# A fused attention and expert kernel: the maxima of batches 0 and 1 subtracted on DVE, one exponential for four heads, and new orders on four engines

## The chip, the cores and the metric

The kernel runs on all 8 cores of one Trainium2 chip. Each core takes 4 of the 32 batch entries and shares nothing with the others. The metric is the device time of the slowest core in microseconds (us); a run's profile shows one execution, on the slowest of its cores.

## What is computed

The reference, cut to what matters:

```python
x = x + tanh(g_xattn) * xattn(layernorm(x), ctx)      # x (32, 256, 256), ctx (32, 77, 128)
x = x + tanh(g_ffn) * ffn(layernorm(x))
# xattn: 16 heads of 16; q = x Wq + bq, k = ctx Wk + bk, v = ctx Wv + bv
attn = softmax(q k^T / 4)                             # 256 x 77 for each head
out = (attn v) Wo + bo
# ffn: a shared expert (256 wide) and 8 experts (128 wide), each silu(x Wg) * (x Wu) Wd,
# the experts weighted by the two largest router probabilities of each token
```

## The kernel before

**Tiles.** A batch entry has 256 tokens: two tiles (t) of 128 partitions. The scores of a batch come in 8 steps s: step s has t = s // 4 and 4 of the 16 heads, so 4 x 77 = 308 columns (HALF) of one of the two PSUM banks of `ps_s` (bank s % 2). `scores(b, s)` (L357) is two matmuls with the queries `qs` as weights and the keys `kbd`, which POOL spreads block-diagonally for four heads in `keys_spread` (L943). `maxima(b, s)` (L733) on DVE writes the negated maxima of the four heads to `mx`. `exps(b, s)` (L578) on ACT then makes four exponentials of 77 columns from PSUM into `pr`, each with its head's negated maximum as bias. The bank is free when they are done: `scores(b, s + 2)` waits for that on the semaphore `a_exp`. `turn_p` (L368) transposes the probabilities in three pieces a tile, `probs_out` copies them to SBUF (piece 0 on ACT, 1 and 2 on DVE), `attend` (L388) multiplies them by the values, `normalise` (L750) on DVE divides by the sums, and `turn_o`, `attended_out`, `out_proj` (L410) and `residual` (L762) give the first output. `norm2_stats`, POOL's `inv_std2`, ACT's `norm2`, `turn_x2`, `x2_hi` and `x2_lo` (L781) give the input of the experts as a sum of two fp32r halves.

**Experts.** The work of a batch on the experts is 10 chunks m of 128 hidden columns: `gate_up(b, m)` (L448) is 12 matmuls of 256 columns, `gate_tanh` (ACT), `gate` (DVE or POOL) and `hidden` (DVE, L832) give the product, POOL's `weighted` multiplies it by the token's coefficient, `hidden_hi` (ACT) and `hidden_lo` (POOL) split it in two halves, and `down(b, m)` (L477) is 6 matmuls. `gate_up` of chunk n waits until `hidden` of chunk n - 2 has emptied its PSUM bank (`f_h`). `route` (L432), `top2` and `coefs` (DVE, L786 and L810), `turn_coefs` and `coefs_out` give the coefficients, which the DMA queue writes to DRAM and loads again spread over all partitions (`spread_coefs`, L265). The weights come in six pieces by DMA; `weights_hi(n)` on ACT and `weights_lo(n)` on DVE (piece 0) or POOL (1 to 5) split each in halves.

**Order.** Each engine runs a list of such calls written out by hand, in its own order, and waits on semaphores: PE's list starts at L498, ACT's at L658, DVE's at L878, POOL's at L980. An engine that waits holds everything behind it in its list. The lists of the attention of one batch are mixed with those of the experts of the batch before. The start is common: PE multiplies zeros (`keep_warm`), DVE and POOL normalise the first batch, and SP's queue loads inputs in the order x of batch 0, constants, context, wk, wv, wq, bo, x of batch 1, wo, wr and three pieces of the experts' weights; then it waits for the values, writes them block-diagonally in 12 transfers (`spread_values`, L234), and loads the rest.

## Time and profile before

| | us |
|---|---|
| median of 3 runs (177.54 to 177.72) | 177.66 |
| span of the profiled execution, slowest core (core 3) | 175.6 |
| spans of the 8 cores | 172.0 to 175.6 |
| PE, DVE, ACT, POOL busy in the span | 163.1, 97.0, 99.9, 110.8 |
| matmuls on PE | 1238 |

The span runs from the first to the last instruction of that core; the median of the runs is 2.06 us above it. A PE that is busy is not a PE at its peak, since matmuls overlap and their records run into each other. "Idle before" a group is the time in which the engine stood still just ahead of its instructions, and the arrow names what released it. A DMA issue has a time from issue to landing.

### The profile page before, as it was taken

The page shows a single profiled execution, that of the slowest core. Times are in us where ns is not written, and L with a number is a line of the kernel's source. Part 1 is how long each engine was busy: PE and PEld are TensorE (multiplying, and loading weights), DVE is VectorE, ACT ScalarE, POOL GpSimd, SP SyncE. Part 2 cuts the span into 40 slices and gives each one's busy share as a digit, 9 for nine tenths or more (in the row PEclk, how much of TensorE's full clock was granted, in tenths as well). Part 3 has the DMA queues.
Part 4 walks back from the last instruction along what each step waited for, and adds up shares of the span by engine and source line. Part 5 has one row for each costly group of instructions (what it writes and reads, how often), then busy time and mean ns, then how long its engine had stood idle before and what let it go on. Part 6 is the DMA issues. An engine that isn't in the chain of part 4 may idle for free.

```text
span 175.6 us, 3693 instructions; the slowest of 8 cores (172.0 to 175.6 us)
## 1 busy us (share of the span) xinstructions
PE 163.1 (93%) x1238; PEld 153.6 (87%) x1238; DVE 97.0 (55%) x298; ACT 99.9 (57%) x298; POOL 110.8 (63%) x142
## 2 busy tenths in 40 slices
...
DMA packets 6109, 12.11 MB, mean 69 GB/s; under 512 B 709, under 2 KB 3916, under 8 KB 5580
## 3 DMA queue, kind: packets, MB, share of 16 engines
q1 hardware_dynamic: 6092, 11.89, 21.5%
...
## 4 chain that ended last, share of the span: by engine, by line
PE 71%; ACT 8%; DMA 8%; DVE 7%; issue 3%; SPq 1%; POOL 0%; DVEq 0%; ACTq 0%; POOLq 0%
PE ps_gu L466 30%; PE ps_d L490 13%; PE ps_c L397 7%; ACT pr L585 4%; DMA ffn_whole<-coef_scratch 4%; PE ps_c L416 3%; DMA wk<-in_wk 3%; PE ps_s L365 3%; PE ps_c L384 2%; PE ps_a L336 2%; PE ps_s L490 2%; PE ps_b L384 2%; ACT qs L575 1%; PE ps_s L344 1%; DVE wg L858 1%
## 5 line engine op out<-in xcount | busy, mean ns | idle before, releaser
L972 POOL TENSOR_TENSOR h<-hf,h 128x256 fp32r<-128x256 f32 x38 | 27.8, 736 | 15.3 <-ACT h L638 15.0
L466 PE MATMUL ps_gu<-x2T,wg 128*128 128x256 f32 x240 | 36.5, 287 | 0.3 <-issue 0.3
L466 PE MATMUL ps_gu<-x2T,wu 128*128 128x256 f32 x240 | 35.3, 282 | 0.0
L585 ACT ACTIVATE pr<-ps_s,mx 128x77 f32<-128x77 f32 x128 | 30.8, 338 | 6.9 <-DVE mx L737 6.5
L466 PEld LDWEIGHTS ps_gu<-x2T,wg 128*128 128x128 f32 x240 | 31.4, 189 | 0.6 <-issue 0.5
L466 PEld LDWEIGHTS ps_gu<-x2T,wu 128*128 128x128 f32 x240 | 31.6, 188 | 0.0
L490 PE MATMUL ps_d<-wd,h 128*128 128x256 f32 x210 | 31.5, 286 | 0.0
L967 POOL TENSOR_TENSOR hf<-hf,ffn_whole 128x256 f32<-128x256 f32 x32 | 23.3, 736 | 9.4 <-DVE hf L838 6.4
L623 ACT ACTIVATE ffn_whole<-ps_gu 128x256 f32<-128x256 f32 x31 | 11.9, 385 | 29.6 <-PE ps_gu L466 29.6
L490 PEld LDWEIGHTS ps_d<-wd,h 128*128 128x128 f32 x210 | 27.6, 189 | 0.1
L950 POOL TENSOR_TENSOR kbd<-kt,consts 128x616 fp32r<-128x616 f32 x16 | 19.5, 1221 | 11.4 <-DVE kt L721 7.3
L830 DVE SCALAR_TENSOR_TENSOR ffn_whole<-ffn_whole,ps_gu 128x256 f32<-128x256 f32 x31 | 13.0, 420 | 21.1 <-ACT ffn_whole L623 21.0
L838 DVE TENSOR_TENSOR hf<-ps_gu,ffn_whole 128x256 f32<-128x256 f32 x40 | 16.9, 423 | 11.6 <-POOL ffn_whole L959 9.8
L397 PE MATMUL ps_c<-vbd,pT 128*128 128x136 f32 (+1 forms) x160 | 20.1, 279 | 1.5 <-DVE pT L747 1.5
L397 PEld LDWEIGHTS ps_c<-vbd,pT 128*128 128x128 f32 (+1 forms) x160 | 19.2, 189 | 2.0 <-DVE pT L747 2.0
L638 ACT CAST h<-hf 128x256 fp32r<-128x256 f32 x40 | 16.0, 404 | 5.7 <-PE ps_s L490 2.4
L737 DVE TENSOR_REDUCE mx<-ps_s 128x4 f32<-128x308 f32 x32 | 15.1, 473 | 7.4 <-PE ps_s L365 6.9
L365 PE MATMUL ps_s<-kbd,qs 128*128 128x308 f32 x64 | 15.6, 336 | 2.3 <-ACT pr L585 1.5
L959 POOL TENSOR_TENSOR ffn_whole<-ffn_whole 128x256 f32<-128x256 f32 x9 | 6.6, 730 | 13.1 <-ACT ffn_whole L628 12.9
L365 PEld LDWEIGHTS ps_s<-kbd,qs 128*128 128x128 f32 x64 | 9.8, 189 | 4.9 <-DVE qs L730 3.1
L730 DVE SCALAR_TENSOR_TENSOR qs<-ps_a,consts,qs 64x256 fp32r<-64x256 f32 x16 | 7.7, 483 | 6.8 <-ACT qs L575 6.3
L575 ACT ACTIVATE qs<-ps_a,consts 64x256 fp32r<-64x256 f32 x16 | 7.5, 468 | 3.6 <-PE ps_a L336 3.3
...
## 6 DMA issues: line engine op xcount, KB each, us to landing
...
x<-in_x SPq DMA_DIRECT2D x4, 256.0 KB, 3.1
out<-x SPq DMA_DIRECT2D x3, 256.0 KB, 2.2
wk<-in_wk SPq DMA_DIRECT2D x1, 256.0 KB, 5.4
wq<-in_wq SPq DMA_DIRECT2D x1, 256.0 KB, 5.5
```

The costliest lines, as they stand in the source:

```text
L365: last = mm(ps_s[:, s % 2, 0:HALF], qs[:, g, t * P:(t + 1) * P], kbd[:, n, g], start=(n == 0), stop=(n == 1))
L397: last = mm(ps_c[:, m * VW:(m + 1) * VW], pT[0:rows, t, at], vbd[0:rows, i, :, m, b], start=(i == 0), stop=(i == NB - 1))
L466: last = mm(ps_gu[:, n_ch % 2, at:at + S], w2[:, w, k, c * P:(c + 1) * P], x2T[:, b % 2, a, k], start=(n == 0), stop=(n == 3 * KD - 1))
L490: last = mm(d_cols(b, t), h2[:, n_ch % HBUF, a, t * P:(t + 1) * P], wd[:, w, column_of(b, m)], start=(m == 0 and n == 0 and (t == 0 or b = ...
L585: last = nc.scalar.activation(pr[:, t, m, at:at + LK], ps_s[:, s % 2, j * LK:(j + 1) * LK], ACT.Exp, bias=mx[:, s, j:j + 1])
L638: nc.scalar.copy(h2[:, n_ch % HBUF, 0], hf[:, n_ch % HBUF]).then_inc(f_hhi, 1)
L737: V.tensor_reduce(mx[:, s], ps_s[:, s % 2, 0:HALF].rearrange("p (j k) -> p j k", j=HPS), AX.X, ALU.max, negate=True).then_inc(a_mx, 1)
L830: V.scalar_tensor_tensor(sg[:, c], th[:, c], 1.0, ps_gu[:, c, 0:S], ALU.add, ALU.mult).then_inc(f_sg_dve, 1)
L838: V.tensor_tensor(hf[:, n_ch % HBUF], ps_gu[:, c, S:2 * S], sg[:, c], ALU.mult).then_inc(f_h, 1)
L950: G.tensor_tensor(kbd[:, :, g].rearrange("p n (j k) -> p n j k", j=HG), kt[:, b, :, g].unsqueeze(2).broadcast_to([P, 2, HG, LK]), key_mask ...
L967: G.tensor_tensor(v, v, coef_rows[b % 2][:, column_of(b, m) - NSH], ALU.mult).then_inc(f_hc, 1)
L972: G.tensor_tensor(h2[:, n_ch % HBUF, 1], hf[:, n_ch % HBUF], f32(h2[:, n_ch % HBUF, 0]), ALU.subtract).then_inc(f_hlo, 1)
```

## The change

In batches 0 and 1 (`shifted_on_dve`) a new function `shifted(b, s)` on DVE adds the four negated maxima, broadcast over the 77 columns of their heads, to the 308 scores in PSUM and writes the sums to `pr` in SBUF. `exps(b, s)` is there one exponential of 308 columns on ACT, from `pr` to `pr`. A PSUM bank of scores is then free when `shifted` is done (semaphore `a_sub`), and `emptied(b, s)` gives the semaphore and the count to wait for. Batches 2 and 3 keep four exponentials of 77 columns with the maxima as bias. The lists of PE, ACT, DVE and POOL are written in new orders from start to end. What is computed is the same, with the same matmuls, and SP's list is unchanged.

```diff
+def shifted_on_dve(b):
+    return b < 2
...
+        def emptied(b, s):
+
+            n = NSTEP * b + s + 1
+            on_dve = sum(shifted_on_dve(k // NSTEP) for k in range(n))
+            return (a_sub, on_dve) if shifted_on_dve(b) else (a_exp, n)
...
                 if b > 0 or s > 1:
-                    pe.wait_ge(a_exp, NSTEP * b + s - 1)
+                    pe.wait_ge(*emptied(*divmod(NSTEP * b + s - 2, NSTEP)))
...
-            keep_warm(42); keys(0); keys(1); keys(2); turn_x(0); values(0); values(1); queries(0); keys(3)
-            scores(0, 0); scores(0, 1); bias_through_wo(); scores(0, 2); scores(0, 3); turn_p(0, 0, 0); turn_x(1)
-            scores(0, 4); turn_p(0, 0, 1); scores(0, 5); turn_p(0, 0, 2); queries(1); scores(0, 6); scores(0, 7)
-            attend(0, 0); scores(1, 0); turn_p(0, 1, 0); turn_p(0, 1, 1); turn_p(0, 1, 2); scores(1, 1)
-            attend(0, 1); scores(1, 2); turn_o(0); scores(1, 3); out_proj(0); scores(1, 4); turn_p(1, 0, 0)
-            scores(1, 5); turn_p(1, 0, 1); turn_p(1, 0, 2); attend(1, 0); turn_x2(0); scores(1, 6); scores(1, 7)
-            turn_p(1, 1, 0); gate_up(0, 0); gate_up(0, 1); turn_p(1, 1, 1); turn_p(1, 1, 2); route(0)
-            gate_up(0, 2); attend(1, 1); turn_coefs(0); down(0, 0); turn_x(2); gate_up(0, 3); queries(2)
...
+            keep_warm(42); turn_x(0); keys(0); queries(0); values(0); values(1); keys(1); keys(2); scores(0, 0)
+            keys(3); scores(0, 1); scores(0, 2); turn_x(1); scores(0, 3); turn_p(0, 0, 0); bias_through_wo()
+            scores(0, 4); scores(0, 5); turn_p(0, 0, 1); turn_p(0, 0, 2); queries(1); scores(0, 6); scores(0, 7)
+            attend(0, 0); scores(1, 0); turn_p(0, 1, 0); turn_p(0, 1, 1); turn_p(0, 1, 2); scores(1, 1); attend(0, 1)
+            scores(1, 2); turn_o(0); scores(1, 3); scores(1, 4); out_proj(0); scores(1, 5); turn_p(1, 0, 0)
+            scores(1, 6); turn_p(1, 0, 1); turn_p(1, 0, 2); attend(1, 0); turn_x2(0); scores(1, 7); turn_p(1, 1, 0)
+            route(0); gate_up(0, 0); gate_up(0, 1); turn_coefs(0); gate_up(0, 2); turn_x(2); gate_up(0, 3)
+            turn_p(1, 1, 1); queries(2); down(0, 0); turn_p(1, 1, 2); gate_up(0, 4); attend(1, 1); scores(2, 0)
+            scores(2, 1); gate_up(0, 5); gate_up(0, 6); turn_o(1); scores(2, 2); down(0, 1); down(0, 2); out_proj(1)
...
             def exps(b, s):
                 t, m, h = s // (2 * KD), s // 2 % KD, s % 2
+                if shifted_on_dve(b):
+                    act.wait_ge(*emptied(b, s))
+                    own = pr[:, t, m, h * HALF:(h + 1) * HALF]
+                    nc.scalar.activation(own, own, ACT.Exp).then_inc(a_exp, 1)
+                    return
...
-            norm(0); keys_hi(0); keys_hi(1); keys_hi(2); values_out(0); values_out(1); queries_hi(0, 0)
-            gains_tanh(); queries_hi(0, 1); wr_hi(); keys_hi(3); queries_hi(0, 2); queries_hi(0, 3); exps(0, 0)
-            exps(0, 1); norm(1); exps(0, 2); exps(0, 3); probs_out(0, 0); exps(0, 4); exps(0, 5); weights_hi(0)
+            norm(0); keys_hi(0); queries_hi(0, 0); queries_hi(0, 1); values_out(0); queries_hi(0, 2); values_out(1)
+            queries_hi(0, 3); keys_hi(1); keys_hi(2); wr_hi(); keys_hi(3); gains_tanh(); norm(1); exps(0, 0)
+            exps(0, 1); exps(0, 2); probs_out(0, 0); exps(0, 3); weights_hi(0); weights_hi(1); exps(0, 4); exps(0, 5)
             queries_hi(1, 0); exps(0, 6); queries_hi(1, 1); queries_hi(1, 2); bias_gained_out(); exps(0, 7)
-            probs_out(0, 1); weights_hi(1); queries_hi(1, 3); weights_hi(2); exps(1, 0); exps(1, 1); norm(2)
-            attended_out(0); exps(1, 2); exps(1, 3); weights_hi(3); probs_out(1, 0); weights_hi(4); exps(1, 4)
-            norm2(0); exps(1, 5); x2_hi(0); exps(1, 6); exps(1, 7); probs_out(1, 1); gate_tanh(0, 0)
-            gate_tanh(0, 1); gate_tanh(0, 2); route_exp(0); hidden_hi(0, 0); weights_hi(5); hidden_hi(0, 1)
-            coefs_out(0); gate_tanh(0, 3); queries_hi(2, 0); queries_hi(2, 1); queries_hi(2, 2); attended_out(1)
...
+            probs_out(0, 1); weights_hi(2); queries_hi(1, 3); exps(1, 0); weights_hi(3); attended_out(0); exps(1, 1)
+            weights_hi(4); exps(1, 2); exps(1, 3); probs_out(1, 0); weights_hi(5); norm(2); norm2(0); exps(1, 4)
+            exps(1, 5); x2_hi(0); route_exp(0); gate_tanh(0, 0); gate_tanh(0, 1); exps(1, 6); coefs_out(0)
+            hidden_hi(0, 0); probs_out(1, 1); gate_tanh(0, 2); exps(1, 7); hidden_hi(0, 1); norm(3); gate_tanh(0, 3)
+            queries_hi(2, 0); queries_hi(2, 1); gate_tanh(0, 4); hidden_hi(0, 2); exps(2, 0); queries_hi(2, 2)
+            hidden_hi(0, 3); attended_out(1); gate_tanh(0, 5); exps(2, 1); hidden_hi(0, 4); queries_hi(2, 3)
...
+            def shifted(b, s):
+                t, m, h = s // (2 * KD), s // 2 % KD, s % 2
+                dve.wait_ge(a_mx, NSTEP * b + s + 1)
+                if b > 0:
+                    dve.wait_ge(a_pTp, TPB * 3 * (b - 1) + 3 * (t + 1))
+                V.tensor_tensor(pr[:, t, m, h * HALF:(h + 1) * HALF].rearrange("p (j k) -> p j k", j=HPS),
+                                ps_s[:, s % 2, 0:HALF].rearrange("p (j k) -> p j k", j=HPS),
+                                mx[:, s].unsqueeze(2).broadcast_to([P, HPS, LK]), ALU.add).then_inc(a_sub, 1)
...
-            norm_stats(0); keys_lo(0); bv_spread(); x_out(0); keys_lo(1); ones(); norm_stats(1); keys_lo(2)
-            queries_lo(0, 0); queries_lo(0, 1); maxima(0, 0); keys_lo(3); maxima(0, 1); queries_lo(0, 2)
-            queries_lo(0, 3); maxima(0, 2); maxima(0, 3); x_out(1); maxima(0, 4); maxima(0, 5); probs_out(0, 0, 1)
-            probs_out(0, 0, 2); maxima(0, 6); maxima(0, 7); queries_lo(1, 0); bias_gained(); norm_stats(2)
-            normalise(0, 0); maxima(1, 0); queries_lo(1, 1); probs_out(0, 1, 1); probs_out(0, 1, 2)
-            queries_lo(1, 2); weights_lo(0); maxima(1, 1); normalise(0, 1); queries_lo(1, 3); maxima(1, 2)
-            maxima(1, 3); residual(0); norm2_stats(0); probs_out(1, 0, 1); probs_out(1, 0, 2); maxima(1, 4)
-            norm_stats(3); maxima(1, 5); maxima(1, 6); x2_lo(0); maxima(1, 7); normalise(1, 0); gate(0, 0)
-            hidden(0, 0); probs_out(1, 1, 1); gate(0, 1); probs_out(1, 1, 2); top2(0); coefs(0); gate(0, 2)
-            hidden(0, 1); normalise(1, 1); x_out(2); hidden(0, 2); queries_lo(2, 0); queries_lo(2, 1)
...
+            norm_stats(0); x_out(0); keys_lo(0); norm_stats(1); queries_lo(0, 0); queries_lo(0, 1); queries_lo(0, 2)
+            ones(); queries_lo(0, 3); keys_lo(1); maxima(0, 0); keys_lo(2); bv_spread(); shifted(0, 0); keys_lo(3)
+            maxima(0, 1); shifted(0, 1); maxima(0, 2); shifted(0, 2); maxima(0, 3); shifted(0, 3); x_out(1)
+            maxima(0, 4); maxima(0, 5); probs_out(0, 0, 1); shifted(0, 4); shifted(0, 5); probs_out(0, 0, 2)
+            maxima(0, 6); shifted(0, 6); maxima(0, 7); queries_lo(1, 0); bias_gained(); shifted(0, 7); normalise(0, 0)
+            queries_lo(1, 1); maxima(1, 0); probs_out(0, 1, 1); probs_out(0, 1, 2); shifted(1, 0); maxima(1, 1)
+            queries_lo(1, 2); queries_lo(1, 3); shifted(1, 1); normalise(0, 1); maxima(1, 2); shifted(1, 2)
+            norm_stats(2); maxima(1, 3); maxima(1, 4); shifted(1, 3); shifted(1, 4); residual(0); norm2_stats(0)
+            probs_out(1, 0, 1); probs_out(1, 0, 2); maxima(1, 5); shifted(1, 5); maxima(1, 6); weights_lo(0)
+            shifted(1, 6); x2_lo(0); maxima(1, 7); normalise(1, 0); top2(0); coefs(0); gate(0, 0); hidden(0, 0)
+            norm_stats(3); gate(0, 1); hidden(0, 1); shifted(1, 7); x_out(2); gate(0, 2); probs_out(1, 1, 1)
+            hidden(0, 2); probs_out(1, 1, 2); queries_lo(2, 0); gate(0, 4); queries_lo(2, 1); hidden(0, 3)
...
-            values_zero(); inv_std1(0); keys_spread(0, 0); keys_spread(0, 1); inv_std1(1); keys_spread(0, 2)
-            keys_spread(0, 3); keys_spread(1, 0); keys_spread(1, 1); keys_spread(1, 2); biased(0); inv_std1(2)
-            keys_spread(1, 3); weights_lo(1); weights_lo(2); keys_spread(2, 0); inv_std2(0); biased(1)
-            weights_lo(3); keys_spread(2, 1); wr_lo(); weights_lo(4); keys_spread(2, 2); keys_spread(2, 3)
-            hidden_lo(0, 0); gate(0, 3); inv_std1(3); hidden_lo(0, 1); weighted(0, 2); weighted(0, 3)
...
+            inv_std1(0); values_zero(); keys_spread(0, 0); inv_std1(1); keys_spread(0, 1); keys_spread(0, 2)
+            keys_spread(0, 3); keys_spread(1, 0); wr_lo(); keys_spread(1, 1); keys_spread(1, 2); weights_lo(1)
+            biased(0); biased(1); keys_spread(1, 3); weights_lo(2); keys_spread(2, 0); inv_std1(2); inv_std2(0)
+            weights_lo(3); hidden_lo(0, 0); inv_std1(3); weights_lo(4); gate(0, 3); keys_spread(2, 1); weighted(0, 2)
+            weighted(0, 3); hidden_lo(0, 1); keys_spread(2, 2); hidden_lo(0, 2); keys_spread(2, 3); hidden_lo(0, 3)
...
```

## Rows read from the trace of the kernel before

**Rows 1.** The page: busy us, share of the span and instructions by engine.
```profile
PE 163.1 (93%) x1238; PEld 153.6 (87%) x1238; DVE 97.0 (55%) x298; ACT 99.9 (57%) x298; POOL 110.8 (63%) x142
```

**Rows 2.** Windows: stretch, length, each engine's busy us, granted clock, DMA share, GB/s.
```profile
21.56:47.21 25.65, 21.53 (x146) 18.17 (x144) 18.54 (x47) 24.02 (x71) 20.54 (x18) 1.00 0.33 105
47.21:59.10 11.89, 11.34 (x94) 10.97 (x95) 8.74 (x33) 5.29 (x15) 7.59 (x7) 1.00 0.01 2
...
66.11:172.44 106.33, 106.11 (x873) 105.03 (x872) 56.59 (x182) 54.89 (x172) 67.94 (x95) 1.00 0.12 39
```

**Rows 3.** Waits of PE: for whom, us in total, times, longest.
```profile
PE ps_s L365 <- ACT pr L585: 1.5, 4, 0.8
```

**Rows 4.** The chain that ended last: start, us, what.
```profile
7.69 2.39 PE ps_s L344 x4
...
11.97 1.71 PE ps_b L354 x4
13.67 0.89 PE ps_c L354 x4
14.56 1.74 PE ps_a L336 x8
```

**Rows 5.** Timeline to 27 us: start, duration, engine, line, operation.
```profile
0.74 4.63 POOL L941 MEMSET vbd<- 128x5440 f32 x1 [0.29 <-POOLq L1040]
...
3.15 0.43 SPq L253 DMA_DIRECT2D wq<-in_wq  x1
...
4.38 0.15 DVE L710 BATCH_NORM_AGGREGATE mv<-stats 128x2 f32<-128x6 f32 x1
...
6.84 1.09 ACT L551 ACTIVATE xh<-x,shift,rstd 128x256 f32<-128x256 f32 x2 [4.82 <-POOL shift L921]
...
17.36 1.14 PE L365 MATMUL ps_s<-kbd,qs 128*128 128x308 f32 x4 [0.55 <-DVE qs L730]
...
21.56 0.48 DVE L737 TENSOR_REDUCE mx<-ps_s 128x4 f32<-128x308 f32 x1 [0.38 <-PE ps_s L365]
...
26.82 0.86 DVE L737 TENSOR_REDUCE mx<-ps_s 128x4 f32<-128x308 f32 x2 [0.82 <-PE ps_s L365]
```

**Rows 6.** DMA issues: KB each, us from issue to landing.
```profile
wq<-in_wq SPq DMA_DIRECT2D x1, 256.0 KB, 5.5
```

**Rows 7.** Groups by line and shape: busy us, mean ns, idle before.
```profile
L585 ACT ACTIVATE pr<-ps_s,mx 128x77 f32<-128x77 f32 x128 | 30.8, 338 | 6.9 <-DVE mx L737 6.5
...
L967 POOL TENSOR_TENSOR hf<-hf,ffn_whole 128x256 f32<-128x256 f32 x32 | 23.3, 736 | 9.4 <-DVE hf L838 6.4 <-DMA ffn_whole<-coef_scratch 2.9
L950 POOL TENSOR_TENSOR kbd<-kt,consts 128x616 fp32r<-128x616 f32 x16 | 19.5, 1221 | 11.4 <-DVE kt L721 7.3 <-PE ps_s L365 4.1
...
L838 DVE TENSOR_TENSOR hf<-ps_gu,ffn_whole 128x256 f32<-128x256 f32 x40 | 16.9, 423 | 11.6 <-POOL ffn_whole L959 9.8 <-POOL h L972 1.0
...
L737 DVE TENSOR_REDUCE mx<-ps_s 128x4 f32<-128x308 f32 x32 | 15.1, 473 | 7.4 <-PE ps_s L365 6.9
...
L721 DVE SCALAR_TENSOR_TENSOR kt<-ps_s,consts,kt 128x308 f32<-128x308 f32 x2 | 1.1, 535 | 5.1 <-ACT kt L542 5.1
```

**Rows 8.** Timeline, from 43 to 47 us.
```profile
43.03 0.74 DVE L706 BATCH_NORM_STATS2 stats<-x 128x6 f32<-128x256 f32 x2
...
46.53 0.68 DVE L783 TENSOR_TENSOR x2T<-ps_a,x2T 128x512 fp32r<-128x512 f32 x1
...
47.32 0.95 PE L466 MATMUL ps_gu<-x2T,wg 128*128 128x256 f32 x6 [0.32 <-issue]
```

**Rows 9.** Timeline, the coefficients of batch 0 on DVE.
```profile
52.17 0.18 DVE L790 TENSOR_REDUCE lg<-ps_a 128x16 f32<-128x32 f32 x1
...
55.59 0.17 DVE L824 TENSOR_TENSOR coef<-ex,einv 128x16 f32<-128x16 f32 x1
```

**Rows 10.** The chain that ended last, at 58 and at 73 us.
```profile
58.57 7.40 DMA ffn_whole<-coef_scratch
...
73.00 1.44 PE ps_gu L466 x12
```

More of the change, by code:

```diff
@@ L508, in _ @@
-            scores(2, 5); turn_p(2, 0, 2); down(0, 3); gate_up(0, 7); down(0, 4); turn_x2(1); gate_up(0, 8)
-            gate_up(0, 9); route(1); scores(2, 6); down(0, 5); scores(2, 7); down(0, 6); attend(2, 0)
-            turn_coefs(1); down(0, 7); turn_p(2, 1, 0); turn_x(3); gate_up(1, 0); queries(3); turn_p(2, 1, 1)
-            down(0, 8); turn_p(2, 1, 2); gate_up(1, 1); scores(3, 0); scores(3, 1); down(0, 9); gate_up(1, 2)
-            scores(3, 2); gate_up(1, 3); attend(2, 1); gate_up(1, 4); turn_o(2); down(1, 0); gate_up(1, 5)
@@ new lines, in _ @@
+            turn_p(1, 1, 1); queries(2); down(0, 0); turn_p(1, 1, 2); gate_up(0, 4); attend(1, 1); scores(2, 0)
+            scores(2, 1); gate_up(0, 5); gate_up(0, 6); turn_o(1); scores(2, 2); down(0, 1); down(0, 2); out_proj(1)
+            scores(2, 3); gate_up(0, 7); turn_p(2, 0, 0); down(0, 3); gate_up(0, 8); scores(2, 4); scores(2, 5)
+            down(0, 4); turn_p(2, 0, 1); turn_x2(1); turn_p(2, 0, 2); gate_up(0, 9); route(1); gate_up(1, 0)
+            attend(2, 0); scores(2, 6); down(0, 5); turn_coefs(1); down(0, 6); turn_x(3); scores(2, 7); gate_up(1, 1)
@@ new lines, in _ @@
+            turn_p(2, 1, 0); queries(3); gate_up(1, 2); turn_p(2, 1, 1); down(0, 7); scores(3, 0); down(0, 8)
+            down(0, 9); turn_p(2, 1, 2); gate_up(1, 3); attend(2, 1); scores(3, 1); gate_up(1, 4); turn_o(2)
+            scores(3, 2); gate_up(1, 5); down(1, 0); out_proj(2); scores(3, 3); scores(3, 4); gate_up(1, 6)
+            down(1, 1); scores(3, 5); down(1, 2); turn_p(3, 0, 0); gate_up(1, 7); down(1, 3); scores(3, 6)
+            gate_up(1, 8); turn_p(3, 0, 1); turn_x2(2); turn_p(3, 0, 2); down(1, 4); gate_up(1, 9); route(2)
@@ L887, in _ @@
-            hidden(0, 1); normalise(1, 1); x_out(2); hidden(0, 2); queries_lo(2, 0); queries_lo(2, 1)
-            hidden(0, 3); gain_half(); maxima(2, 0); gate(0, 4); queries_lo(2, 2); maxima(2, 1); residual(1)
-            maxima(2, 2); hidden(0, 4); queries_lo(2, 3); norm2_stats(1); maxima(2, 3); gate(0, 5); hidden(0, 5)
-            hidden(0, 6); probs_out(2, 0, 1); maxima(2, 4); gate(0, 7); hidden(0, 7); probs_out(2, 0, 2)
-            maxima(2, 5); x2_lo(1); top2(1); coefs(1); maxima(2, 6); gate(0, 8); hidden(0, 8); maxima(2, 7)
```

115 lines of the change are left out of this document (56 added, 59 removed).

## The prediction

> **What bounds the kernel now.** I read the page first, then windows over the span, then the waits of PE and the chain that ended last, then the timeline of the first 66 us, where the change acts. PE is busy for 163.1 of 175.6 us [rows 1]. The windows show where the rest is. From 66.11 us to the last matmul at 172.44 us PE is busy for 106.11 of 106.33 us [rows 2]: there nothing can be won and only a new stall can cost. Before that, in the 25.65 us from the fourth step of maxima, `maxima(0, 3)`, to the end of `x2_lo(0)`, PE is busy for only 21.53 us, POOL for 20.54, DVE for 18.54 and ACT for 24.02 [rows 2]. ACT is at 94% and is the bound of this stretch; PE waits for its exponentials four times [rows 3]. The end of the stretch matters because from there PE has the matmuls of the experts to fill itself with: `gate_up(0, 0)` starts at 47.32 us, right behind the end of `x2_lo(0)` at 47.21 us [rows 8]. As the matmuls are the same in number and shape, the new time is the old one minus what PE reaches this point earlier, plus the new stalls behind it, minus the old ones. The last 3 us, behind the last matmul, have the same instructions in both.
>
> **Part 1, the start.** (a) POOL now computes the first `inv_std1` ahead of the zeroing of `vbd`, which ran until 0.74 + 4.63 = 5.37 us; the statistics were there at 4.38 + 0.15 = 4.53 us, so `norm(0)` moves from 6.84 to about 6.0 us [rows 5]. (b) PE turns x first and has `queries(0)` behind `keys(0)` alone. `norm(0)` takes 1.09 us, so the turns start at 7.15 us and end at 8.0; `keys(0)`, two of the four matmuls that take 2.39 us from 7.69 us [rows 4], ends near 9.2; wq lands at 3.15 + 5.5 = 8.65 us [rows 5, 6] and holds nothing. Matmuls of one shape, those of `values`, take 1.71 us for four from 11.97 us and 0.89 us for four from 13.67 us [rows 4]: PE runs at the lower of its two levels (1.2 GHz) up to there and at 2.4 GHz after. So `queries(0)`, 1.74 us at the high level [rows 4], takes 3.4 us here and ends at 12.6 us instead of 16.3. (c) This lead of 3.7 us doesn't last: `values`, `keys(1)` and `keys(2)` now stand between it and `scores(0, 0)`, 0.89 + 0.89 + 1.2 us at the high level [rows 4] and 0.8 more if it comes late, which gives a start near 15.8 us for 17.36 [rows 5]. `values(1)` ends at 14.4 us for 14.56 [rows 4], so SP's queue, which waits for it with its 12 transfers and the second half of the weights behind them, keeps its times. And the keys of the later steps are late: ACT and DVE do the queries first, so `keys_lo(1)` ends near 16.9 us, and then POOL spreads three groups at 1.22 us each [rows 7]: the fourth is ready at 20.5 us, `scores(0, 3)` takes its 0.5 us, and `maxima(0, 3)` starts at 21.15 us instead of 21.56 [rows 5]. **The lead here is 0.4 us.**
>
> **Part 2, the scores of batches 0 and 1.** ACT loses four exponentials a step: 30.8 us over 32 steps are 0.96 us [rows 7]. The trace has no exponential of 308 columns; it lies between one of 77 columns, 0.34 us, and the DVE pass over 308, 0.535 us [rows 7]. I take 0.47, nearer to the second since width is what it has; ACT gains 0.5 us a step, 6 us in the 12 steps of this stretch (5 of batch 0, 7 of batch 1). It takes in `weights_hi(5)`, 1.3 us, so its 24.02 us become some 19.3. ACT is no longer the bound, and the price of the exponential is covered: even at 0.96 it would be where it is now.
> DVE gains the new operation. It isn't in the trace either: below is the product of 256 columns, PSUM and SBUF in, SBUF out, at 423 ns; above is the three-operand pass over 308 columns at 535 ns; the maximum over the same 308 columns of PSUM takes 473 ns [rows 7]. I take 0.48, and since two successive ones on DVE take 0.86 us together [rows 5], 0.43 us of DVE's time each when it doesn't wait. 12 of them are 5.2 us. Out of the stretch go `norm_stats(3)`, about 1.0 us with its aggregates [rows 8], and `maxima(1, 7)`, 0.43 us. DVE's work is 18.54 + 5.2 - 1.4 = 22.3 us. So the heaviest engine of the stretch has 22.3 us of work where it had 24.02, but now it is the engine on which each step depends twice: maximum, then subtraction, the second waiting for the first.
> At ACT's share of 94% the stretch would take 23.8 us. Followed step by step down DVE's new list with the durations above, it takes 24.2 us (92%): `shifted(0, 7)` ends near 28.7 us, `residual(0)` near 38.7, `weights_lo(0)` of 2.1 us near 44.2, and `x2_lo(0)`, which stands behind it and behind `x2_hi(0)` at 44.5 us, near 45.35 us. **The stretch gives 25.65 - 24.2 = 1.45 us; the lead is 1.85 us**, with 45.35 for 47.21 us. At the bounds of the operation (0.38 and 0.49 us when not waiting) it is 12 x 0.05 = 0.6 us more or less.
> What would the notes make of it? The table in VectorE: DVE Perf Modes of the Trainium skill (section on the TRN2 errata) charges a fixed cost per instruction: 172 cycles for ACT from PSUM and 224 from SBUF at 1.2 GHz, 120 cycles for DVE from PSUM at 0.96 GHz. Estimated from it, four exponentials are 0.83 us, the wide one 0.44 and the subtraction 0.45 us. The same page, in its rules for kernel authors, says to minimise the number of DVE operations because each one drains the pipe before the next; by this rule every subtraction costs DVE its full duration. The trace agrees only in part: two maxima take 0.86 us and not 2 x 0.473 [rows 5, 7]. By the rule the 12 subtractions cost 5.8 us in place of 5.2, and the lead would be 1.25 us.
>
> **Part 3, from there to 59 us.** Before, PE was busy for 11.34 of 11.89 us [rows 2], so 0.55 us were idle; counted at the pace of later stretches (1.44 us for a `gate_up` [rows 10]) the same calls lose 0.8 us. The new order puts `route(0)`, `top2(0)` and `coefs(0)` ahead of `gate(0, 0)` and `hidden(0, 0)` on DVE. On PE `route(0)` and two `gate_up` take 0.9 + 2 x 1.44 us and end near 49.15 us. `gate_up(0, 2)` waits for `hidden(0, 0)`. DVE is done with `x2_lo`, `maxima(1, 7)` and `normalise(1, 0)` at 46.45 us; `top2` and `coefs` took 55.76 - 52.17 = 3.6 us [rows 9]; so they end near 50.05, `gate` and `hidden` near 50.9 us. PE stands idle from 49.15 to 50.95 us but for the 0.25 us of `turn_coefs(0)`: **1.55 us, against 0.8 before, so 0.75 of the lead is lost**. Behind it I see no further stall to 59 us: `hidden(0, 1)` is ready at 52.8 us, when PE has done `gate_up(0, 2)` and `turn_x(2)`.
> The coefficients are ready 5.7 us earlier (50.05 for 55.76 us). Their load ended at 58.57 + 7.40 = 65.97 us [rows 10], the last of the chain ahead of POOL's `weighted`; it now ends near 60.3 us, and nothing else loads then.
>
> **Part 4, the rest.** The orders of batches 2 and 3 mix the same calls with one or two calls of distance more or less. PE was idle for 0.22 us in 106 [rows 2], with ACT, DVE and POOL busy for 52, 53 and 64%. I price it at nothing, since each chunk still has another chunk or more of PE's work between `gate_up` and its `down`; a stall here adds its whole length.
>
> **The sum.** 175.6 - 1.85 + 0.75 = 174.5 us of span. The runs' median is 177.66 - 175.6 = 2.06 us above the profiled span, so the time is 176.6 us, 1.1 us or 0.6% less.
>
> **The rivals.** *DVE's chain becomes the bound and takes longer than ACT's (slower).* For it: every step now passes DVE twice, through two PSUM banks, amid copies that PE waits for, and DVE was at 72% in this stretch because it waited for others; each such wait is now lost. Against it: its lists were ordered anew, and the work is below ACT's. It decides when DVE's share in the stretch is under 88%: then 22.3 / 0.88 = 25.3 us, the lead is 0.75 us and part 3 eats it. At 83%, midway between 94 and 72, the stretch takes 26.9 us: 0.4 - 1.25 - 0.75 = 1.6 us slower, 179.3 us. By the skill's rule of draining (section on the drain in the same page) this rival grows more likely.
> *The stall of part 3 doesn't come, the lead stays (more gained).* If `hidden(0, 0)` is ready in time, because `top2` and `coefs` take 2 us and not 3.6, the lead of 1.85 and the old 0.8 are both kept: 177.66 - 2.65 = 175.0 us. A DVE at 100% gives as much.
> *The gain is given back by a new stall (no change).* POOL's `weighted(0, 2)` and `weighted(0, 3)` now stand ahead of `hidden_lo(0, 1)`, and `hidden(0, 4)` and so `gate_up(0, 6)` wait behind them. With the coefficients at 60.3 us, three of POOL's operations of 0.736 us and `hidden` of 0.423 [rows 7] end this chain at 62.9 us. PE, followed down its list, gets there at 63.2: the margin is 0.3 us, and beyond it each us that the load is late is lost. 1.4 us late, and the gain is gone: 177.7 us.
>
> **How the numbers follow.** The measurement tells 0.2% (0.35 us) from no change. I give 0.45 to the forecast (175.8 to 177.3 us), 0.14 to more gained, 0.14 to no change, 0.27 to the slower case. Faster has 0.59. The range from 175.0 to 179.0 us holds the forecast, the first case's edge and most of the slower case; the likeliest one's own is 175.8 to 177.3 us.
>
> **What the new profile would show.** `queries(0)` on PE at 9 us and `maxima(0, 3)` near 21 us, each step right or wrong by its own time; ACT near 75% and DVE above 90% busy from there to `x2_lo(0)`, which ends at 45.4 us; a subtraction of 0.48 us and an exponential of 0.47; PE idle for over 1 us ahead of `gate_up(0, 2)`, released by DVE's `hf`; and PE without idle time from 62 us. I am wrong if `x2_lo(0)` ends after 46.5 us, or if PE waits for over 0.5 us in all behind 62 us.

## The result: 2.25% slower, and the profile after

The changed kernel takes 180.87 us (median of 4 runs, 180.63 to 181.55) and the kernel before 177.60 us beside it. The ratio is 1.0225, with a 95% interval of 1.0187 to 1.0263. The forecast was 176.6 us, and the range of 175.0 to 179.0 us doesn't hold the result. In some executions of some kernels the cores of one die show a lower clock and the time is longer; the medians below count such runs where they occurred, the ratios don't.

The cores of the profiled execution come first: the span and the mean granted TensorE clock of each.

```profile
core 1: 175.3 us, clock 0.990
core 2: 179.5 us, clock 0.952
core 3: 176.5 us, clock 0.971
core 4: 174.5 us, clock 0.980
```

The time of the kernel is that of its slowest core, so 179.5 us of span and not the 174.5 us of core 4. Clock and span go together: cores 0 and 7 are like core 2, and cores 5 and 6 are like core 3. In the profile before, every core stood at 0.99 or above and the spans lay between 172.0 and 175.6 us.

The page (core 2, as all views below unless another core is named), its first part and the clock in 40 slices:

```profile
PE 165.9 (92%) x1238; PEld 158.3 (88%) x1238; DVE 106.6 (59%) x314; ACT 91.7 (51%) x250; POOL 109.4 (61%) x142
...
PEclk9969669999956999999999999999999999999999
```

The row answers to [rows 1]. DVE has its 16 subtractions, ACT has 48 exponentials less, and PE has the same 1238 matmuls, which now take 2.8 us more. The slices with a 5 or 6 tell where: around 12 us, from 18 to 27 us, and from 49 to 58 us. The windows (columns as in [rows 2]) say it more closely:

```profile
22.09:49.25 27.16, 22.84 (x146) 20.06 (x144) 24.17 (x54) 18.60 (x32) 19.70 (x19) 0.93 0.32 100
20.00:26.00 6.00, 6.00 (x24) 5.55 (x24) 3.71 (x8) 3.97 (x6) 1.71 (x2) 0.51 0.14 38
45.00:60.00 15.00, 12.87 (x85) 12.51 (x84) 11.08 (x36) 5.22 (x15) 4.25 (x7) 0.77 0.04 13
62.00:176.40 114.40, 114.40 (x936) 113.28 (x935) 63.69 (x194) 58.18 (x184) 73.26 (x101) 1.00 0.10 36
```

From 62 us on PE is never idle. From 20 to 26 us it isn't either, but its granted clock is 0.51, close to the lower of its two levels (1.2 GHz), so it does half the work. Between 45 and 60 us it is 0.77. The first line is the stretch of part 2 of the prediction, from `maxima(0, 3)` to the end of `x2_lo(0)`. The two stretches of low clock on the other cores rank them. In 18 to 28 us the granted clock is 0.66 to 0.69 on cores 0, 2 and 7 and 0.83 on the other five; in 45 to 60 us it is 0.77 on cores 0, 2 and 7, 0.89 on cores 3, 5 and 6, and 1.00 on cores 1 and 4. The spans are 178.0 to 179.5, 176.4 to 176.5, and 174.5 and 175.3 us.

Two waits of PE come ahead of the two stretches (for whom, us in total, times, longest):

```profile
PE ps_s L375 <- POOL kbd L974: 2.7, 2, 2.1
PE ps_a L452 <- issue: 2.1, 1, 2.1
```

The wait for ACT's exponentials of [rows 3] is gone, as the change meant. In its place stand these two of 2.1 us. The timeline shows the first (rows as in [rows 5]; L974 spreads a group of keys on POOL, L734 is `keys_lo` on DVE, L375 are `scores`):

```profile
15.38 0.68 PE L375 MATMUL ps_s<-kbd,qs 128*128 128x308 f32 x2
...
16.68 0.54 DVE L734 SCALAR_TENSOR_TENSOR kt<-ps_s,consts,kt 128x308 f32<-128x308 f32 x1
...
17.30 2.44 POOL L974 TENSOR_TENSOR kbd<-kt,consts 128x616 fp32r<-128x616 f32 x2 [3.97 <-DVE kt L734]
...
18.66 0.53 PE L375 MATMUL ps_s<-kbd,qs 128*128 128x308 f32 x2 [2.09 <-POOL kbd L974]
...
24.05 1.59 PE L375 MATMUL ps_s<-kbd,qs 128*128 128x308 f32 x4
```

`keys_lo(1)` ends at 17.22 us, POOL has idled for 3.97 us and needs 1.2 us a group, and PE, whose list has `scores(0, 1)` next, stands still until 18.66 us. The four score matmuls at 24.05 us then take 1.59 us; four took 1.14 us in [rows 5].

The second is around `x2_lo(0)` (L880 is DVE's `weights_lo(0)`, L1001 POOL's `weights_lo(3)`, L805 `x2_lo(0)`, L452 `route(0)`, L812 and L846 the first and the last operation of `top2` and `coefs`):

```profile
43.99 2.92 POOL L1001 TENSOR_TENSOR wg<-ffn_whole,wg 128x1280 fp32r<-128x1280 f32 x1
...
44.61 3.65 DVE L880 TENSOR_TENSOR wg<-ffn_whole,wg 128x1280 fp32r<-128x1280 f32 x1
...
48.57 0.68 DVE L805 TENSOR_TENSOR x2T<-ps_a,x2T 128x512 fp32r<-128x512 f32 x1
...
49.35 0.25 PE L452 MATMUL ps_a<-wr,x2T 128*128 128x16 f32 x1 [2.13 <-issue]
...
50.82 0.19 DVE L812 TENSOR_REDUCE lg<-ps_a 128x16 f32<-128x32 f32 x1 [0.57 <-PE ps_a L454]
...
52.73 0.17 DVE L846 TENSOR_TENSOR coef<-ex,einv 128x16 f32<-128x16 f32 x1
```

`weights_lo(0)` takes 3.65 us on DVE, beside POOL's `weights_lo(3)`, which started 0.62 us before it and runs until 46.91 us. `x2_lo(0)` behind it ends at 49.25 us, and PE waits for 2.13 us. In the chain that ended last (start, us, what) the two `gate_up` calls behind it stand with nearly twice the time of a later pair:

```profile
50.78 5.33 PE ps_gu L476 x24
...
67.34 2.88 PE ps_gu L476 x24
```

**Where 3.9 us of span come from**, core 2 after against core 3 before. `maxima(0, 3)` starts at 22.09 us for 21.56 [rows 5]: 0.5 us. From there to the end of `x2_lo(0)` it is 49.25 - 22.09 = 27.16 us for 25.65 [rows 2]: 1.5 us. From there to `gate_up(0, 0)` it is 1.4 us for 0.1, as `route(0)` now stands between: 1.3 us. And from `gate_up(0, 0)`, which starts at 50.64 us, to the end it is 128.9 us for 128.3, though `route(0)` has left this part: 0.6 us. On cores 1 and 4 of the changed kernel, which had no low clock near 50 us, this last part takes 126.2 us.

So the theory after the result was: the operations cost what was forecast, and the loss is two idle times of PE of 2.1 us, one from late keys and one from a `weights_lo(0)` that POOL holds up (called the hold below), each of which is followed on the slowest core by a stretch at the lower clock, called a fall. The rivals were that the subtractions themselves cost the time, as longer work on DVE's chain, and that the new orders did by other ways than these two gaps.

### The profile page after: what moved, and what is told of

It reads as the page before. It is cut to its first block, busy times and chain, and to the rows that moved or that the text cites. A ratio compares the mean times of both kernels' runs of the same rounds, so it can differ in the third digit from the quotient of the medians.

```text
span 179.5 us, 3661 instructions; the slowest of 8 cores (174.5 to 179.5 us)
## 1 busy us (share of the span) xinstructions
PE 165.9 (92%) x1238; PEld 158.3 (88%) x1238; DVE 106.6 (59%) x314; ACT 91.7 (51%) x250; POOL 109.4 (61%) x142
## 3 DMA queue, kind: packets, MB, share of 16 engines
q1 hardware_dynamic: 6092, 11.89, 20.3%
## 4 chain that ended last, share of the span: by engine, by line
PE 81%; issue 5%; DVE 4%; DMA 4%; POOL 2%; SPq 2%; ACT 1%; DVEq 0%; POOLq 0%
PE ps_gu L476 34%; PE ps_d L500 14%; PE ps_c L407 9%; PE ps_s L375 5%; PE ps_c L426 4%; DMA x<-in_x 4%; PE ps_a L346 3%; PE ps_b L394 2%; PE ps_s L500 2%; PE ps_c L394 2%; POOL kbd L974 1%; PE ps_b L416 1%; PE ps_a L452 1%; PE ps_a L454 1%; PE ps_a L330 1%
## 5 line engine op out<-in xcount | busy, mean ns | idle before, releaser
L476 PE MATMUL ps_gu<-x2T,wg 128*128 128x256 f32 x240 | 37.9, 295 | 0.0
L476 PE MATMUL ps_gu<-x2T,wu 128*128 128x256 f32 x240 | 36.5, 289 | 0.0
L476 PEld LDWEIGHTS ps_gu<-x2T,wg 128*128 128x128 f32 x240 | 33.0, 197 | 0.1
L476 PEld LDWEIGHTS ps_gu<-x2T,wu 128*128 128x128 f32 x240 | 32.8, 195 | 0.0
L974 POOL TENSOR_TENSOR kbd<-kt,consts 128x616 fp32r<-128x616 f32 x16 | 19.5, 1226 | 9.1 <-PE ps_s L375 5.1
L375 PE MATMUL ps_s<-kbd,qs 128*128 128x308 f32 x64 | 17.3, 368 | 2.7 <-POOL kbd L974 2.7
L599 ACT ACTIVATE pr<-ps_s,mx 128x77 f32<-128x77 f32 x64 | 15.3, 333 | 4.1 <-DVE mx L750 4.0
L375 PEld LDWEIGHTS ps_s<-kbd,qs 128*128 128x128 f32 x64 | 11.0, 207 | 4.2 <-issue 3.4
```

Of the source, the lines that this page charges most:

```text
L375: last = mm(ps_s[:, s % 2, 0:HALF], qs[:, g, t * P:(t + 1) * P], kbd[:, n, g], start=(n == 0), stop=(n == 1))
L476: last = mm(ps_gu[:, n_ch % 2, at:at + S], w2[:, w, k, c * P:(c + 1) * P], x2T[:, b % 2, a, k], start=(n == 0), stop=(n == 3 * KD - 1))
L599: last = nc.scalar.activation(pr[:, t, m, at:at + LK], ps_s[:, s % 2, j * LK:(j + 1) * LK], ACT.Exp, bias=mx[:, s, j:j + 1])
L974: G.tensor_tensor(kbd[:, :, g].rearrange("p n (j k) -> p n j k", j=HG), kt[:, b, :, g].unsqueeze(2).broadcast_to([P, 2, HG, LK]), key_mask ...
```

## Experiments

Unless a sentence says otherwise, a kernel is the changed one with the edit shown. Those of the first four were timed against 177.37 us of the kernel before, the next four against 177.52, the last three against 177.58. Ratios are to the kernel before.

### 1. The operation without the orders

The lists are those of the kernel before; each `maxima` of batches 0 and 1 has its `shifted` right behind it, and ACT has the wide exponential.

```diff
-            maxima(1, 3); residual(0); ...; maxima(1, 4)
+            maxima(1, 3); shifted(1, 3); residual(0); ...; maxima(1, 4); shifted(1, 4)
```

> The four lists of the kernel before, with each subtraction put right behind its maximum on DVE and the wide exponentials. Theory A (the loss comes from two idle gaps of PE of 2.1 us that the new orders open, each followed by 3.4 or 6.8 us at 1.2 GHz): no such gap, no fall of the clock behind 14 us, 177 to 178.5 us. Theory B (the operation loads DVE so much that the attention of batches 0 and 1 ends later, whatever the order): 180 us or more, x2_lo(0) ending 2 us or more later than 47.2 us.

It took 182.24 us (median of 4), ratio 1.0264 (1.0237 to 1.0292). Timeline of its slowest core (core 7):

```profile
33.50 2.91 POOL L1001 TENSOR_TENSOR wu<-ffn_whole,wu 128x1280 fp32r<-128x1280 f32 x1
33.69 4.07 DVE L882 TENSOR_TENSOR wg<-ffn_whole,wg 128x1280 fp32r<-128x1280 f32 x1
...
39.34 0.90 PE L416 MATMUL ps_b<-consts,on 128*128 128x128 f32 x3 [3.25 <-DVE on L783]
```

With the old lists it is slower too: the theory had expected no such gap here and 177 to 178.5 us, and missed, and the time is one that its rival had named. The trace shows the same hold at another place: `weights_lo(0)`, which POOL's operation preceded by 0.2 us, takes 4.07 us, and PE waits for 3.25 us for a `normalise` behind it. From `maxima(0, 3)` to the end of `x2_lo(0)` it is 29.1 to 31.4 us on the eight cores, and in the kernel before 25.7 on all. This alone doesn't separate the subtractions from the hold; experiment 11 takes the hold away.

### 2. The orders without the operation

```diff
 def shifted_on_dve(b):
-    return b < 2
+    return False
```

and the calls of `shifted` are out of DVE's list.

> The new lists without the subtractions, with four exponentials of 77 columns for every step as before. Theory A: both gaps stay, the one ahead of scores(0, 1) for the keys and the one ahead of route(0) for the weights' split on DVE, and the clock falls behind them: 180 us or more. Theory B: DVE is relieved of 7.7 us, so 177.6 us or less.

It took 192.09 us, ratio 1.0839 (1.0807 to 1.087). PE's waits on its slowest core (core 6):

```profile
PE ps_s L375 <- ACT pr L599: 8.3, 5, 4.7
PE ps_s L375 <- POOL kbd L974: 2.6, 2, 1.9
```

The new lists put more of ACT's work ahead of its exponentials, and with four narrow ones a step this makes 8.3 us of waiting; the stretch to `x2_lo(0)` takes 40.2 us on this core. The first gap, for `kbd`, is there without any subtraction: it belongs to the order. The second, which the theory expected too, shrank to 0.6 us: DVE was so late that POOL's operation had ended before `weights_lo(0)` started, at 55.98 us, and it took 1.48 us. The orders need the operation, and neither half is worth having alone.

### 3. Both gaps filled

```diff
-            keys(3); scores(0, 1);
+            keys(3); keep_warm(32); scores(0, 1);
...
-            route(0); gate_up(0, 0);
+            keep_warm(32); route(0); gate_up(0, 0);
```

`keep_warm(32)` is 32 matmuls of zeros into a PSUM tile that nobody reads. It adds work on PE and takes no wait away.

> The kernel after, with 32 multiplications of zeros (1.8 us at 2.4 GHz) on PE in each of the two gaps, ahead of scores(0, 1) and ahead of route(0). Nothing that PE waits for comes earlier. Theory A: the granted clock stays at 1.0 behind 14 us on every core and the slowest core loses its 3.4 us or so at half clock: 176.5 to 178 us. Theory B, or a clock that falls for another reason: 180.5 us or more, with 0.95 to 0.99 as mean clock as in the kernel after.

It took 177.52 us (11 runs), ratio 1.0009 (0.9987 to 1.0032). All eight cores have a granted clock of 0.99, and their spans are 173.8 to 174.7 us. With 64 matmuls more, and with late keys and a `weights_lo(0)` of 3.65 us as before, 2.2% are gone: that part of the loss was the clock. The second window on its slowest core (core 0) reads

```profile
45.00:60.00 15.00, 14.66 (x136) 14.22 (x135) 11.03 (x40) 6.89 (x19) 6.95 (x10) 1.00 0.21 72
```

against 0.77 above.

### 4. `weights_lo(0)` earlier

```diff
-            ...; maxima(1, 6); weights_lo(0)
+            ...; maxima(1, 6)
...
-            queries_lo(1, 3); shifted(1, 1); normalise(0, 1)
+            queries_lo(1, 3); shifted(1, 1); weights_lo(0); normalise(0, 1)
```

> The kernel after, with weights_lo(0) on DVE moved from ahead of shifted(1, 6) and x2_lo(0) to behind shifted(1, 1). Theory A: it takes 2.1 us there and not 3.65, x2_lo(0) ends 1.5 to 2 us earlier, the second gap shrinks and the second fall of the clock goes: 178 to 179.5 us, the first gap and the first fall stay. If the work is only shifted within a full DVE list, residual(0) and with it x2_lo(0) come 2 us later and the time stays at 180.9 us.

Its four runs took 179.07, 179.15, 180.04 and 201.53 us, which gives no ratio. The cores of the profiled one (179.07 us) fell into two kinds. The first fence is core 0, the second core 1:

```profile
33.27 2.87 POOL L1001 TENSOR_TENSOR wd<-ffn_whole,wd 128x1280 fp32r<-128x1280 f32 x1
33.34 4.16 DVE L880 TENSOR_TENSOR wg<-ffn_whole,wg 128x1280 fp32r<-128x1280 f32 x1
```

```profile
34.68 1.48 DVE L880 TENSOR_TENSOR wg<-ffn_whole,wg 128x1280 fp32r<-128x1280 f32 x1
34.77 4.16 POOL L1001 TENSOR_TENSOR wd<-ffn_whole,wd 128x1280 fp32r<-128x1280 f32 x1
```

On core 0 POOL came first at 33.27 us, and DVE's operation, which started at 33.34 us, took 4.16 us; on cores 4 and 6 it took 3.5. On core 1 DVE came first by 0.09 us and took 1.48; POOL's took 4.16. From `maxima(0, 3)` to the end of `x2_lo(0)` the first kind of core took 29.0 us and the second 25.3 to 25.4. The same instruction takes 1.48 or up to 4.16 us, and what decides is which engine starts first. The place was bad, since the race was open there.

### 5 and 6. One gap filled at a time

Experiment 5 has only the first `keep_warm(32)` of experiment 3, experiment 6 only the second.

> The kernel after with the 32 multiplications of zeros in the first gap alone, ahead of scores(0, 1). If each gap brings its own fall of the clock, the one near 19 us goes and the one near 49 us stays on some cores: 178.5 to 180 us. If the falls come with the amount of work in general, both stay and the time is 180.9 us.

> The kernel after with the multiplications of zeros in the second gap alone, ahead of route(0). If each gap brings its own fall, the one near 49 us goes and the one near 19 us stays: 178 to 179.5 us, since the slow half of the early matmuls lies partly beside DVE's work, while behind the second gap PE is the bound. Otherwise 180.9 us.

5 took 178.74 us (10 runs), ratio 1.0093 (1.0047 to 1.0138); 6 took 178.30 us (10 runs), ratio 1.0068 (1.0035 to 1.0101). The windows of 5 on its slowest core (core 5), then of 6 (core 2):

```profile
16.00:28.00 12.00, 10.16 (x83) 8.82 (x83) 11.11 (x25) 9.36 (x20) 8.12 (x8) 1.00 0.21 66
45.00:60.00 15.00, 12.87 (x90) 12.31 (x89) 10.57 (x39) 6.74 (x18) 5.68 (x8) 0.89 0.20 71
```

```profile
16.00:28.00 12.00, 9.28 (x44) 7.51 (x43) 8.93 (x20) 8.58 (x17) 5.25 (x6) 0.86 0.13 37
45.00:60.00 15.00, 14.66 (x135) 14.21 (x134) 12.66 (x40) 7.67 (x21) 7.00 (x7) 1.00 0.15 61
```

Each fill takes away the fall behind its own gap and leaves the other. Against experiment 3 the first fall costs 1.0068 - 1.0009 = 0.6% and the second 1.0093 - 1.0009 = 0.8%. Together they cost 1.0225 - 1.0009 = 2.2%, 0.7 points more than the sum, which is about as much as the intervals allow. A likely reason, not tested, is the slowest core: in each of the four runs of the changed kernel it has a mean clock of 0.952, as both falls are long on it, while in the runs behind the ratios of experiments 5 and 6 no core is below 0.969.

### 7. POOL waits for DVE

```diff
                 pool.wait_ge(w_fhi, n + 1)
+                if n == 3:
+                    pool.wait_ge(w_flo_dve, 1)
```

POOL's `weights_lo(3)` now starts when DVE's `weights_lo(0)` is done; PE gets no fill.

> The kernel after, with POOL's weights_lo(3) made to wait until DVE's weights_lo(0) is done, so that the two operations with two SBUF inputs don't overlap. If the overlap is what stretched DVE's to 3.65 us: 1.5 us for it, x2_lo(0) 2.1 us earlier, a second gap of under 0.3 us, no fall of the clock near 49 us, 177 to 178.5 us. If DVE was slow for another reason, 3.65 us and 180.9 us stay.

It took 176.79 us (10 runs), ratio 0.9972 (0.995 to 0.9995). Its slowest core (core 7):

```profile
43.91 1.48 DVE L880 TENSOR_TENSOR wg<-ffn_whole,wg 128x1280 fp32r<-128x1280 f32 x1
...
45.53 2.90 POOL L1003 TENSOR_TENSOR wg<-ffn_whole,wg 128x1280 fp32r<-128x1280 f32 x1 [2.20 <-DVE wg L880]
...
46.45 0.69 DVE L805 TENSOR_TENSOR x2T<-ps_a,x2T 128x512 fp32r<-128x512 f32 x1 [0.67 <-ACT x2T L620]
```

One wait more on an engine with room, and 2.5% of time less. The hold and the second fall are gone, PE's idle time there is 0.72 us, and the window from 45 to 60 us has a clock of 1.00. From `maxima(0, 3)`, at 22.71 us, to the end of `x2_lo(0)` it is now 24.43 us. In the changed kernel it was 27.16, but core 2 there has the longer of two kinds of first fall. Like with like: on the cores with the longer one the stretch took 26.9 to 27.2 us in the changed kernel and 25.7 here (cores 0 and 6), with the shorter one 25.7 to 25.8 (cores 3 to 6) and 24.2 to 24.7. So the hold costs some 1.5 us of the stretch and the longer fall about as much: DVE gets 3.65 - 1.48 = 2.2 us back and then waits 0.67 us for ACT's half of `x2T`.

### 8 and 10. Keys earlier

Experiment 8 moves `keys(1)` with its ACT and DVE halves ahead of `queries(0)`; experiment 10 moves `keys(1)` and `keys(2)`, and has the wait of experiment 7.

```diff
-            turn_x(0); keys(0); queries(0); values(0); values(1); keys(1); keys(2); scores(0, 0)
+            turn_x(0); keys(0); keys(1); queries(0); values(0); values(1); keys(2); scores(0, 0)
```

> The kernel after, with keys(1), keys_hi(1) and keys_lo(1) moved on PE, ACT and DVE to right behind those of group 0, ahead of queries(0). If the late keys make the first gap: POOL has the second group of keys 2 us or more earlier, the gap ahead of scores(0, 1) shrinks from 2.1 to under 0.5 us, no fall of the clock near 19 us, maxima(0, 3) 1 to 2 us earlier, 178 to 179.5 us with the second gap still there. If the first gap costs nothing since DVE bounds what follows, 180.5 us or more.

> The kernel after with the wait on POOL, and keys(1) and keys(2) with their parts on ACT and DVE ahead of queries(0), as in the old start. If the late keys are what holds the scores of batch 0, maxima(0, 3) starts 1.5 us earlier or more against the kernel after and the first gap is under 1 us: 175.3 to 176.5 us. If the gap only moves to a later group of keys, or queries(0) at the lower clock loses as much, 176.8 us.

8 took 179.55 us, ratio 1.0148 (1.0069 to 1.0227). PE's longest wait on its slowest core (core 7):

```profile
PE ps_s L375 <- POOL kbd L974: 2.8, 1, 2.8
```

The gap only moved, from `scores(0, 1)` to `scores(0, 2)`, and grew; behind it the clock fell, to 0.86 over 16 to 28 us. The time is below that of the changed kernel, but the intervals overlap. The runs of experiment 10 took 177.31, 178.32, 191.98, 193.28 and 193.51 us, which gives no ratio; the profiled one, of 177.31 us, has spans of 173.3 to 175.2 us, and the clock still fell between 18 and 30 us. PE waited at most 0.8 us at a time for keys, but now for 1.2 to 2.2 us ahead of `scores(0, 2)` for DVE's `shifted(0, 0)`, and on three cores for about 2 us for the transfers of the values. So the gap moved once more, to another engine. It shows no gain over experiment 7, and what order closes the first gap without a fill stays open.

### 9. The wait of experiment 7 and the fill of experiment 5

> Both remedies together: POOL's weights_lo(3) waits for DVE's weights_lo(0), and 32 multiplications of zeros fill the first gap. If the two falls of the clock and the stretched operation are the whole loss, no core falls below full clock behind 14 us and x2_lo(0) ends near 45 us: 175.3 to 176.3 us, faster than the kernel before by about 1% and than the one with the wait alone by 0.5 to 1 us. If the first fall costs nothing once the second is gone, 176.8 us as with the wait alone.

It took 176.33 us (10 runs), ratio 0.9941 (0.9915 to 0.9966): the fastest kernel here, though the interval meets that of experiment 7. The first window of its slowest core (core 7), whose clock is 1.00 in the second too, then the core with the shortest span and the one with the longest:

```profile
16.00:28.00 12.00, 10.27 (x82) 8.79 (x81) 10.85 (x25) 9.36 (x20) 7.39 (x8) 1.00 0.16 44
```

```profile
core 4: 171.0 us, clock 1.000
...
core 7: 174.2 us, clock 1.000
```

On core 7 `maxima(0, 3)` starts at 22.22 us, `x2_lo(0)` ends at 46.93 us, a stretch of 24.7 us, `gate_up(0, 0)` starts at 47.92 us, and 126.3 us follow. Against the kernel before, the start is 0.7 us later, the stretch 0.9 us shorter, the way from `x2_lo(0)` to `gate_up(0, 0)` 0.9 us longer (`route(0)`, which only moved), and the rest 2.0 us shorter: 1.4 us less in all (unrounded), for a span of 174.2 against 175.6 us.

### 11. The operation alone, with POOL waiting

Experiment 1, and POOL's `weights_lo(1)` waits for DVE's `weights_lo(0)`.

```diff
+                if n == 1:
+                    pool.wait_ge(w_flo_dve, 1)
```

> The operation alone in the old lists, with POOL's weights_lo(1) waiting for DVE's weights_lo(0), so that this isn't stretched from 1.5 to 4.1 us. If the overlap and what follows it made most of the loss of the operation alone: residual(0) 2.5 us earlier, 178.5 to 180 us. If the subtractions alone load DVE too much: 181.5 us or more.

It took 180.08 us (median of 4), ratio 1.0145 (1.0101 to 1.0188), 1.2% below experiment 1. DVE's operation takes 1.49 us. The window from 30 to 38 us on core 4, its slowest, and on core 1, then a wait of PE on core 4:

```profile
30.00:38.00 8.00, 5.84 (x33) 5.05 (x33) 7.60 (x19) 5.23 (x9) 4.30 (x7) 0.82 0.70 270
```

```profile
30.00:38.00 8.00, 6.42 (x42) 5.56 (x42) 6.63 (x14) 5.61 (x10) 6.21 (x3) 1.00 0.06 23
```

```profile
PE ps_c L394 <- DVE on L783: 1.2, 1, 1.2
```

Five cores have a fall that starts between 31.8 and 35.2 us, like core 4's; cores 1, 5 and 7 have none. The cores start their scores at different times (`maxima(0, 3)` at 18.8 to 23.5 us, core 4 last), so compare from there to the end of the kernel: 153.7 us on the three, 154.7 to 155.1 on the five, and 153.3 to 154.0 in the kernel before. So on a core that keeps its clock the subtractions and wide exponentials cost nothing in sum in the old lists: the stretch to `x2_lo(0)` takes 26.5 us for 25.7, and the rest is shorter. But they do open idle time of PE. It waits 1.2 us for a `normalise` (0.6 us there before, for ACT), then twice up to 0.5 us, and behind the second or with the third of these waits the clock falls on the five cores. That these waits bring the fall is likely but wasn't tested with a fill.

## Why the prediction was wrong

**The sizes of the operations: right.** Groups by line (as in [rows 7]):

```profile
L758 DVE TENSOR_TENSOR pr<-ps_s,mx 128x308 f32<-128x308 f32 x16 | 7.4, 474 | 0.3
L592 ACT ACTIVATE pr<-pr 128x308 f32<-128x308 f32 x16 | 7.0, 456 | 3.9 <-DVE pr L758 3.9
```

0.474 us for a forecast of 0.48, and 0.456 for 0.47. Two subtractions back to back on DVE take 0.85 us in the changed kernel and in experiment 9, so the forecast of 0.43 us of DVE's time each holds.

**Part 1, the start: the step that failed is that the late keys cost no more than the lead.** `norm(0)` moved as forecast, from 6.84 to 6.05 us, and `keys_lo(1)` ended at 17.2 us for a forecast of 16.9. But the text followed these only to `maxima(0, 3)` and never asked what PE does between `scores(0, 0)` and `scores(0, 1)`. It is idle for 2.09 us. `maxima(0, 3)` came at 22.09 us and not at 21.15. Even with the gap filled it starts at 20.3 to 21.5 us in experiment 3, and 21.56 us was core 3 of the kernel before, whose other cores stood at 18.4 to 20.5 us. From `maxima(0, 0)` to `maxima(0, 3)` it is 3.6 us before, 5.0 on core 2 after and still 4.4 with the gap filled. The new start is late by itself, and there was no lead of 0.4 us to be had.

**Part 2: the failed step is the price of `weights_lo(0)`, 2.1 us, and with it `x2_lo(0)` at 45.35 us.** It took 3.65 us and `x2_lo(0)` ended at 49.25 us, past the 46.5 us at which the prediction called itself wrong. The rest of the part holds: with the hold taken away (experiment 7) the stretch takes 24.43 us for a forecast of 24.2. DVE's share there is 90% (21.90 of 24.43 us) for a forecast of 92; in the changed kernel DVE was at 89% with the hold counted as work and ACT at 68% (24.17 and 18.60 of 27.16 us). The slower rival was right on the sign and near in size (179.3 us), but not in its mechanism: it had DVE's chain wait twice a step and take 26.9 us, and without the hold the chain took 24.43.
The price of 2.1 us came from a row that was itself held. In the kernel before, this is the instruction between POOL's spread of keys and POOL's next `weights_lo` (start, us):

```profile
32.50 1.23 POOL L950 TENSOR_TENSOR kbd<-kt,consts 128x616 fp32r<-128x616 f32 x1
...
33.00 2.08 DVE L858 TENSOR_TENSOR wg<-ffn_whole,wg 128x1280 fp32r<-128x1280 f32 x1
33.68 4.15 POOL L977 TENSOR_TENSOR wu<-ffn_whole,wu 128x1280 fp32r<-128x1280 f32 x1
37.80 2.90 POOL L977 TENSOR_TENSOR wd<-ffn_whole,wd 128x1280 fp32r<-128x1280 f32 x1
```

The evidence stood in the trace: one POOL operation on 1280 columns takes 4.15 us beside DVE's and the next, alone, 2.90. Read the ends. POOL's `kbd` ends at 33.73 us and DVE's operation 1.35 us later; in the changed kernel POOL's ends at 46.91 us and DVE's at 48.26, again 1.35 us later; in experiment 1 it is 36.41 and 37.76. The distance is a little less than the 1.48 us that the operation takes alone: DVE did next to nothing until POOL was done.

**The clock: not priced at all.** The sum counted an idle time of PE at its length. The forecast had put one of 1.55 us into part 3 and asked for no more; the two real ones, of 2.1 us, were followed by 1.2 GHz for a while, the first on all eight cores and the second on six. The length of one idle time doesn't settle it. Behind the second, also 2.1 us long, cores 1 and 4 kept a clock of 1.00. In experiment 8 core 1 kept it behind an idle time of 2.4 us, and in experiment 11 it fell on five cores although none of the three idle times there is over 1.2 us. The runs show that filling either gap keeps the clock behind it, and no more.

**Part 3: the forecast stall did not come; the step that failed is the 3.6 us of `top2` and `coefs`.** They took from 50.82 to 52.90 us, 2.1 us. The 3.6 us of [rows 9] were held too:

```profile
51.66 2.41 POOL L950 TENSOR_TENSOR kbd<-kt,consts 128x616 fp32r<-128x616 f32 x2
...
52.96 1.15 DVE L801 TENSOR_TENSOR ex<-lg,top 128x16 f32<-128x16 f32 x1
...
54.72 0.73 POOL L972 TENSOR_TENSOR h<-hf,h 128x256 fp32r<-128x256 f32 x1 [0.65 <-ACT h L638]
54.73 0.76 DVE L819 TENSOR_TENSOR ex<-ex,hot 128x16 f32<-128x16 f32 x1
```

Two operations of 16 columns with both inputs in SBUF took 1.15 and 0.76 us and ended within 0.05 us of POOL's; in the changed kernel, with POOL idle, they take 0.16 and 0.17. That is the whole difference. Even at a clock of 1.00 PE did not wait ahead of `gate_up(0, 2)` (experiment 9). The part from `gate_up(0, 0)` on takes 126.2 to 126.3 us in experiment 9, and took 127.5 to 128.3 us on the eight cores before: 1.2 to 2.1 us less, of which 1.0 is `route(0)`. So the rival that had the stall away was right for this part, and was covered by the loss ahead of it; for the old 0.8 us that it kept, 0.2 to 1.1 us are left, by the core.

**Part 4: right.** PE was busy for 114.40 of 114.40 us from 62 us on, and no wait of over 0.1 us stands there. So the rival of a new stall behind the coefficients did not come either.

**Together.** With the hold gone and the first gap filled the kernel is at 176.33 us, 0.3 us from the forecast. The agreement is partly chance: the start is later than forecast, the part behind `x2_lo(0)` better.
